# Attention stage of a two-layer transformer: eight PSUM banks dealt four, three, one, and softmax sums inverted in place

## The chip, the cores and the metric

The kernel runs on one core of a Trainium2 chip. The metric is the device time of one execution in microseconds (us), lower is better. The engines are PE (TensorE), DVE (VectorE), ACT (ScalarE), POOL (GpSimd) and SP (SyncE, here a DMA queue only).

## What is computed

Two transformer blocks one after the other on x of shape 2 x 1024 x 288 in float32, both modulated by a condition vector. The second has a mixture of four experts in place of the MLP. The part that the change touches is the attention, the same in both:

```
qkv = (h @ W_qkv + b_qkv)                      # 16 heads of 18
attn = softmax(q k^T * 18 ** -0.5, axis=-1)    # per batch and head 1024 x 1024
o = attn @ v
x = x + gate * (o @ W_proj + b_proj)
```

## The kernel before

Each layer is four stages, with a barrier of all engines between them: QKV projection (`qkv_stage`), attention (`attention_stage`), output projection, MLP. A stage is written engine by engine; every engine runs its own list in order, and semaphores alone tie the lists together. The order on each engine is therefore fixed by hand.

**QKV stage.** Four blocks of 512 tokens. q and k leave PSUM as a high and a low float32r part, and SP stores them to a scratch tensor in DRAM (line 478). ACT may overwrite a chunk's parts only when its earlier store has landed (the wait ahead of line 518). After the first batch's two blocks, SP waits for their stores, loads rows of ones (`load_ones`, line 425, two DMAs) and then the first group of heads back from the scratch (`load_group`, lines 417 and 419, 18 DMAs); only then does it go on with the stores of the second batch.

**Attention stage.** A group is four heads of one batch; 8 groups. A span is one half (512) of a group's queries; 16 spans. A span takes 8 steps, one for each 128 keys, so 128 steps in all. Keys and queries lie with 54 rows (18 dimensions in three combinations of high and low parts) at partition 0 and at partition 64. Two more rows hold ones on the key side and the negated row maximum (high and low part) on the query side, so that the score matmul subtracts the maximum by itself.

What PE does in a step (line 907 on): four score matmuls (`score`, line 881), one for each head, keys x queries, 512 columns; between them four halves of two maximum units (`max_half`, line 848); then `weigh` of the step before (line 892), which multiplies the exponentials with V. V has a column of ones, so row 18 of each head's 32 output rows is the sum of exponentials.

A maximum unit is 128 queries of one head against all 1024 keys: two matmuls into two banks, then one DVE reduction over 1024 columns (`reduce`, line 785). 16 units make a span. Units run 22 ahead of the steps (`AHEAD`): 22 units come before step 0, then two in every step, so that the last 11 steps (117 to 127) have none. Once a span's maxima are there, PE transposes them (`turn`, line 858), DVE copies the rows out in two parts (lines 795, 797) and SP writes them into the query tile by four DMAs (line 706).

The eight PSUM banks are dealt so: three for scores, two pairs for the ring that maxima, turns and spreads share, one for the output. The rules that follow from it:

```
if HG * st + n >= 3:
    pe.wait_ge(exp_done, HG * st + n - 2)
...
if ring >= 2:
    pe.wait_ge(ring_read, ring - 1)
```

**End of a span.** ACT copies the output to OZ (`finish`, line 763). SP moves the four sum rows to a 128 x 16 tile (line 715), DVE inverts them (`recip`, line 804, three steps after the span's end), SP moves them back to rows (line 719), PE spreads each over its head's 32 partitions by a matmul with the 0/1 matrix `sel` (`spread`, line 867, six steps after the span's end), and DVE multiplies (`divide`, line 810). POOL loads later groups (`load_group`) into three slots in turn.

## Time and profile before

| | |
|---|---|
| median of 3 runs | 1790.68 us (1785.48 to 1794.25) |
| the profiled execution | 1787.09 us, span 1785.3 us |
| busy, share of the span: PE, DVE, ACT, POOL | 89%, 65%, 46%, 16% |
| busy, PE weight loads | 56% |
| mean granted TensorE clock | 0.934 |
| attention stages, from barrier to last division | 125.5 to 533.6 us and 794.8 to 1215.3 us |

A busy PE is not a PE at its peak, since matmuls are pipelined and their ends are modelled. The granted clock is given as a share of 2.4 GHz: 1.00 or 0.50 (1.2 GHz). The times of the trace are counted from the start of the span.

### The profile page before, as it was taken

The numbers are of one execution on the slowest core, as the hardware profiler recorded it, in microseconds if no ns is written. First come the engines' busy times: TensorE is split into PE (matmuls) and PEld (weight loads), VectorE is DVE, ScalarE is ACT, GpSimd is POOL, SyncE is SP. The second block draws the span as 40 slices with busy tenths as digits, with TensorE's granted clock in tenths as the row PEclk, the third lists the DMA queues.
The fourth block names the chain that finished last, engine by engine and source line by source line (L and its number), as shares of the span: only waits on it lengthen the run. The fifth ranks groups of instructions, "written<-read, shape, count | busy, mean of one in ns | idle before, by whom it ended". The sixth has DMA issues, their size and how long they took to land. (4 is left out here: it accounts for less than half of the span.)

```text
span 1785.3 us, 25087 instructions
## 1 busy us (share of the span) xinstructions
PE 1582.0 (89%) x9016; PEld 999.5 (56%) x9016; DVE 1167.6 (65%) x1617; ACT 818.2 (46%) x1478; POOL 284.2 (16%) x337
## 2 busy tenths in 40 slices
PE   4858999999978898858999999987689999899998
PEld 1643333333326797643333333325479889789997
DVE  3628888888816354628888888805475665755554
ACT  0522777777764322532777777752422122222221
POOL 1014222220004000114222220004040220500000
PEclk9876999999999899986999999968799999999999
DMA  6365222220002000355222220002020010100000
GB/s 171 109 167 69 42 42 42 42 41 3 2 3 69 29 0 0 110 168 68 42 42 42 42 43 2 2 1 71 22 72 0 23 47 0 46 0 0 8 19 26
DMA packets 61129, 77.20 MB, mean 43 GB/s; under 512 B 29066, under 2 KB 41420, under 8 KB 61024
## 3 DMA queue, kind: packets, MB, share of 16 engines
q1 hardware_dynamic: 46264, 51.32, 10.2%
q0 software_dynamic: 14784, 24.82, 9.1%
q8 instruction: 49, 0.80, 0.2%
q14 instruction: 32, 0.26, 0.1%
HBM read 53.59 MB, written 21.23 MB: 42 GB/s over the span
## 5 line engine op out<-in xcount | busy, mean ns | idle before, releaser
L785 DVE TENSOR_REDUCE att_neg_max<-att_for_max 128x1 f32<-128x1024 f32 x512 | 603.3, 1220 | 97.5 <-PE att_for_max L848 95.5
L770 ACT ACTIVATE att_probs<-att_scores 128x512 f32<-128x512 f32 x1024 | 532.9, 604 | 263.0 <-PE att_scores L881 262.9
L892 PE MATMUL att_out<-att_probs,V 128*32 128x512 f32 x2048 | 282.1, 624 | 0.0
L881 PE MATMUL att_scores<-att_QS,att_KS 56*128 56x512 f32 x640 | 237.7, 462 | 32.6 <-ACT att_probs L770 32.6
L848 PE MATMUL att_for_max<-att_KS,att_QS 54*128 54x512 f32 x640 | 243.7, 464 | 0.0
L881 PEld LDWEIGHTS att_scores<-att_QS,att_KS 56*128 56x128 f32 x640 | 105.3, 189 | 218.5 <-ACT att_probs L770 169.8
L1297 DVE CAST mlp_hidden_parts<-heads_out 128x512 fp32r<-128x512 f32 x180 | 87.7, 487 | 195.6 <-ACT heads_out L1273 194.7
L1338 PE MATMUL mlp_hidden<-hT,w_parts 128*128 (+1 forms) x756 | 193.5, 401 | 12.8 <-POOLq L1257 8.2
L1273 ACT ACTIVATE heads_out<-mlp_hidden,b 128x512 f32<-128x512 f32 x108 | 74.4, 689 | 268.2 <-PE mlp_hidden L1338 268.2
L1349 PE MATMUL mlp_y<-w_parts,mlp_hidden_parts 128*128 128x288 f32 x1296 | 187.6, 297 | 9.6 <-DVE mlp_hidden_parts L1299 9.5
L848 PE MATMUL att_for_max<-KS,QS 54*128 54x512 f32 x384 | 164.2, 530 | 35.9 <-DMA att_KS<-ones_rows 27.5
L1349 PEld LDWEIGHTS mlp_y<-w_parts,mlp_hidden_parts 128*128 128x128 f32 x1296 | 181.1, 189 | 20.5 <-DVE mlp_hidden_parts L1299 8.3
L1338 PEld LDWEIGHTS mlp_hidden<-hT,w_parts 128*128 128x128 f32 (+1 forms) x756 | 141.3, 193 | 39.9 <-issue 13.4
L1299 DVE TENSOR_TENSOR mlp_hidden_parts<-heads_out,mlp_hidden_parts 128x512 fp32r<-128x512 f32 x180 | 154.9, 861 | 6.2
L881 PE MATMUL att_scores<-QS,KS 56*128 56x512 f32 x384 | 146.0, 456 | 14.3 <-ACT att_probs L770 14.3
L1273 ACT ACTIVATE heads_out<-mlp_hidden,mlp_b 128x512 f32<-128x512 f32 x72 | 49.6, 688 | 190.1 <-PE mlp_hidden L1338 187.3
L881 PEld LDWEIGHTS att_scores<-QS,KS 56*128 56x128 f32 x384 | 66.9, 190 | 117.1 <-ACT att_probs L770 91.6
L1349 PE MATMUL mlp_y<-mlp_w_parts,mlp_hidden_parts 128*128 128x288 f32 x864 | 124.8, 296 | 4.5 <-DVE mlp_hidden_parts L1299 4.5
L1338 PE MATMUL mlp_hidden<-hT,mlp_w_parts 128*128 (+1 forms) x504 | 128.0, 398 | 0.0
L1349 PEld LDWEIGHTS mlp_y<-mlp_w_parts,mlp_hidden_parts 128*128 128x128 f32 x864 | 121.3, 189 | 11.1 <-issue 4.3
L848 PEld LDWEIGHTS att_for_max<-att_KS,att_QS 54*128 54x128 f32 x640 | 105.6, 184 | 11.2 <-DVE heads_out L810 5.8
L848 PEld LDWEIGHTS att_for_max<-KS,QS 54*128 54x128 f32 x384 | 71.4, 218 | 68.6 <-DVE att_neg_max L785 37.1
(128 smaller groups left out, 1422.7 us busy)
## 6 DMA issues: line engine op xcount, KB each, us to landing
qk_halves<-qkv_qk_parts SPq DMA_DIRECT2D x40, 288.0 KB
att_QS<-qk_halves POOLq DMA_DIRECT2D x120, 72.0 KB, 4.7
att_KS<-qk_halves POOLq DMA_DIRECT2D x60, 144.0 KB, 4.9
heads_out<-in_L_cond_w_dram SPq DMA_DIRECT2D x9, 432.0 KB
qk_halves<-qkv_qk_parts SPq DMA_DIRECT2D x16, 216.0 KB
QS<-qk_halves POOLq DMA_DIRECT2D x48, 72.0 KB
KS<-qk_halves POOLq DMA_DIRECT2D x24, 144.0 KB
heads_out<-in_L_cond_w_dram SPq DMA_DIRECT2D x6, 576.0 KB
```

The source lines that it names most:

```text
L770: nc.scalar.activation(PR[st % 2][:, j, :], psS[(HG * st + n) % 3][:], ACT.Exp, scale=SCALE).then_inc(exp_done, 1)
L785: nc.vector.tensor_reduce(negm[half][:, c:c + 1], psM[ring % 2][:].rearrange("p a n -> p (a n)"), AX_X, ALU.max, negate=True).then_inc(rin ...
L848: last = nc.tensor.matmul(psM[ring % 2][:, keys, :], QS[s][rows, half, p, t * P:(t + 1) * P], KS[s][rows, p, keys * BLK:(keys + 1) * BLK], ...
L881: nc.tensor.matmul(psS[(HG * st + n) % 3][:], KS[g % SLOTS][rows, p, k * P:(k + 1) * P], QS[g % SLOTS][rows, half, p, :], start=True, stop ...
L892: last = nc.tensor.matmul(psO[32 * j:32 * j + 32, :], T.V[:, g, k, 32 * j:32 * j + 32], PR[st % 2][:, j, :], start=(k == 0), stop=(k == KT ...
L1273: nc.scalar.activation(g32[f % RING][:], psH[f % RING][:], ACT.Gelu_apprx_tanh, bias=b1[s][:, f:f + 1]).then_inc(gelu_ready, 1)
L1297: nc.vector.tensor_copy(hp[f % RING][:, 0, :], g32[f % RING][:]).then_inc(hi_ready, 1)
L1299: nc.vector.tensor_tensor(hp[f % RING][:, 1, :], g32[f % RING][:], hp[f % RING][:, 0, :].bitcast(F32), ALU.subtract).then_inc(parts_ready, 1)
L1338: last = nc.tensor.matmul(psH[f % RING][:], w1[s][0:rows, ws, f * P:(f + 1) * P], T.hT[0:rows, hs, ds(i * BLK, BLK)], start=(n == 0), stop ...
L1349: last = nc.tensor.matmul(psY[t][:, 0:C], hp[f % RING][:, hpart, t * P:(t + 1) * P], w2[s][:, wpart, f, :], start=(f == 0 and n == 0), sto ...
```

## The change

1. **Banks.** Four banks for scores, one for each head; three single banks for the ring; one for the output. A score waits for the exponential of the same head in the step before. A maximum unit is two fills of one bank each, each reduced by itself (128 x 512) into `part_max`; `combine` takes the smaller of the two negated maxima, once in a span. Each kind of use of the ring now has its own semaphore.
2. **Sums.** PE spreads the sums straight from OZ (`sel` picks row 18 of each head), two steps after the span's end instead of six; DVE inverts the whole 128 x 512 in PSUM (`invert`); POOL multiplies OZ with the inverse, except in the last span, where DVE does. The DMAs of lines 715 and 719 are gone.
3. **Maxima as rows.** One part instead of two: 55 rows instead of 56, one copy by ACT instead of two operations by DVE, two DMAs instead of four.
4. **Ones and the first group.** POOL fills all of the key tiles with ones by memset before their loads. The first group is loaded by POOL's queue, not by SP's. In the attention stage POOL waits for the first rows of maxima before it loads group 2.
5. In steps without maxima the heads go in the order 0, 1, 2, 3.

```diff
-def load_ones(sp, T, K, sem):
-
-    for i in range(2):
-        sp.dma_start(K[i * LANES + ROWS:i * LANES + ROWS + 2, :, :].bitcast(F32), T.ones_rows[:]).then_inc(sem, 16)
...
-                if b == 0:
-
-                    for c in range(QK_CHUNKS):
-                        sp.wait_ge(stored[c], 16 * pieces[c] * (HALVES + 1))
-                    sp.wait_ge(v_filled, 4)
-                    load_ones(sp, T, T.KS0, group_in)
-                    load_group(sp, T, 0, T.QS0, T.KS0, group_in)
-            sp.wait_ge(group_in, LOADS + 32)
...
-            nc.gpsimd.memset(T.ones_rows[:], 1.0).then_inc(v_filled, 1)
+            nc.gpsimd.memset(T.KS0[:].bitcast(F32), 1.0).then_inc(v_filled, 1)
...
+            for c in range(QK_CHUNKS):
+                pool.wait_ge(stored[c], 16 * pieces[c] * (HALVES + 1))
+            load_group(pool, T, 0, T.QS0, T.KS0, group_in)
+            pool.wait_ge(group_in, LOADS)
...
-HEAD_ORDER = (0, 2, 1, 3)
-TURN_LEAD, COPY_LAG, RECIP_LAG, SPREAD_LAG = 3, 1, 3, 6
+TURN_LEAD, COPY_LAG, SPREAD_LAG = 3, 1, 2
+RING = 3
...
+    return (0, 2, 1, 3) if units_of(st) else (0, 1, 2, 3)
...
-        psS = banks("scores", 3)
-        psM = banks("for_max", 2, 2)
+        psS = banks("scores", HG)
+        psM = banks("for_max", RING)
...
+            for s in range(1, SLOTS):
+                nc.gpsimd.memset(KS[s][:].bitcast(F32), 1.0).then_inc(ones_set, 1)
+            pool.wait_ge(ones_set, SLOTS - 1)
+            load(1)
+            pool.wait_ge(m_loaded[0], 32)
+            load(2)
...
+            for span in range(SPANS - 1):
+                g, half = divmod(span, HALVES)
+                pool.wait_ge(spread_read, span + 1)
+                nc.gpsimd.tensor_tensor(T.O[:, g, half * BLK:(half + 1) * BLK], OZ[half][:], IV[half][:], ALU.mult
+                                        ).then_inc(o_ready, 1)
...
+            def rows_out(span):
+                act.wait_ge(turn_ready, span + 1)
+                if span:
+                    act.wait_ge(m_loaded[(span - 1) % HALVES], 32 * ((span - 1) // HALVES + 1))
+                nc.scalar.activation(mrow[:], psM[turns[span] % RING][0:UNITS, 0:P], ACT.Copy).then_inc(turn_read, 1)
...
-                dve.wait_ge(ring_ready, ring + 1)
-                nc.vector.tensor_reduce(negm[half][:, c:c + 1], psM[ring % 2][:].rearrange("p a n -> p (a n)"),
-                                        AX_X, ALU.max, negate=True).then_inc(ring_read, 1)
...
+                n = 2 * q + keys
+                dve.wait_ge(fill_ready, n + 1)
+                nc.vector.tensor_reduce(part_max[half][:, c, keys:keys + 1], psM[fills[q, keys] % RING][:], AX_X, ALU.max,
+                                        negate=True).then_inc(fill_read, 1)
+                if q >= UNITS and q % UNITS == 0 and keys == 0:
+                    combine(q // UNITS - 1)
+
+            def invert(span):
+                dve.wait_ge(spread_ready, span + 1)
+                if span >= HALVES:
+                    dve.wait_ge(o_ready, span - HALVES + 1)
+                nc.vector.reciprocal(IV[span % HALVES][:], psM[spreads[span] % RING][:]).then_inc(spread_read, 1)
...
+            def ring_free(place):
+
+                if place >= RING:
+                    pe.wait_ge(*read_by[place - RING])
...
+                pe.wait_ge(oz_ready, span + 1)
+                ring_free(place)
+                nc.tensor.matmul(psM[place % RING][:], T.sel[:], OZ[span % HALVES][:], start=True, stop=True).then_inc(spread_ready, 1)
...
-                if HG * st + n >= 3:
-                    pe.wait_ge(exp_done, HG * st + n - 2)
-                rows = slice(i * LANES, i * LANES + ROWS + 2)
...
+                if st:
+                    pe.wait_ge(exp_done, HG * (st - 1) + n + 1)
+                rows = slice(i * LANES, i * LANES + ROWS + 1)
```

How the change moves DVE's list, in the attention stage from one span's rows of maxima to the next. Before (`CAST` and the first `TENSOR_TENSOR` are the rows of maxima, the last one the division):

```order
101 L785 TENSOR_REDUCE att_neg_max<-att_for_max 128x1 x12
102 L804 RECIPROCAL att_inverse<-att_sums 128x16
103 L785 TENSOR_REDUCE att_neg_max<-att_for_max 128x1 x4
104 L795 CAST att_neg_max_rows<-att_for_max 16x128
105 L797 TENSOR_TENSOR att_neg_max_rows<-att_for_max,att_neg_max_rows 16x128
106 L785 TENSOR_REDUCE att_neg_max<-att_for_max 128x1 x2
107 L810 TENSOR_TENSOR heads_out<-att_OZ,att_for_max 128x512
```

Sixteen long reductions in a span stood around an inversion of 16 columns and a division. The same place after the change:

```order
98 L781 TENSOR_REDUCE att_neg_max<-att_neg_max_parts 128x16
99 L789 TENSOR_REDUCE att_neg_max_parts<-att_for_max 128x1 x23
100 L798 RECIPROCAL att_inverse_all<-att_for_max 128x512
101 L789 TENSOR_REDUCE att_neg_max_parts<-att_for_max 128x1 x9
102 L781 TENSOR_REDUCE att_neg_max<-att_neg_max_parts 128x16
```

Now 32 short reductions stand around an inversion of 512 columns, which reads the ring.

PE's list after the change, where the first sums of the stage are spread (`L870` is weigh, `L859` a score, `L833` a fill):

```order
144 L859 MATMUL att_scores<-QS_0,KS_0 128x512
145 L833 MATMUL att_for_max<-att_KS,att_QS 128x512
146 L870 MATMUL att_out<-att_probs,V 32x512 x4
147 L848 MATMUL att_for_max<-att_OZ,sel 128x512
148 L859 MATMUL att_scores<-QS_0,KS_0 128x512
149 L833 MATMUL att_for_max<-att_KS,att_QS 128x512
```

The spread stands at the end of the second step after the span's end, with scores and fills of the next step right behind it; before the change it stood four steps later in the same position.

## Rows read from the trace of the kernel before

**Rows 1.** timeline, one step: start us, us, engine, line, what, count, [idle before]
```profile
442.66 0.49 PE L881 MATMUL att_scores<-QS,KS 56*128 56x512 f32 x1
...
443.00 0.70 PE L848 MATMUL att_for_max<-KS,QS 54*128 54x512 f32 x2
...
443.25 2.06 ACT L770 ACTIVATE att_probs<-att_scores 128x512 f32<-128x512 f32 x4 [0.59 <-PE att_scores L881]
...
443.46 2.35 DVE L785 TENSOR_REDUCE att_neg_max<-att_for_max 128x1 f32<-128x1024 f32 x2 [0.30 <-PE att_for_max L848]
...
443.90 0.49 PE L881 MATMUL att_scores<-QS,KS 56*128 56x512 f32 x1 [0.20 <-ACT att_probs L770]
...
444.32 1.07 PE L892 MATMUL att_out<-att_probs,V 128*32 128x512 f32 x8
...
445.32 0.49 PE L881 MATMUL att_scores<-QS,KS 56*128 56x512 f32 x1
```

**Rows 2.** groups by line and shape, DVE: busy us, mean ns | idle
```profile
L785 DVE TENSOR_REDUCE att_neg_max<-att_for_max 128x1 f32<-128x1024 f32 x512 | 603.3, 1220 | 97.5 <-PE att_for_max L848 95.5
...
L804 DVE RECIPROCAL att_inverse<-att_sums 128x16 f32<-128x16 f32 x32 | 7.8, 244 | 30.8 <-DMA att_sums<-att_OZ 30.8
...
L311 DVE RECIPROCAL qkv_rstd<-qkv_std 128x4 f32<-128x4 f32 x8 | 1.4, 171 | 0.5 <-ACT qkv_std L346 0.5
...
L1125 DVE TENSOR_REDUCE proj_den<-proj_ex 128x16 f32<-128x64 f32 x1 | 0.2, 219 | 0.0
```

**Rows 3.** timeline, spread of the inverses and the division behind it
```profile
453.52 1.13 PE L867 MATMUL att_for_max<-att_inverse_rows,sel 128*128 128x512 f32 x2
...
454.69 0.69 DVE L810 TENSOR_TENSOR heads_out<-att_OZ,att_for_max 128x512 f32<-128x512 f32 x1 [0.38 <-PE att_for_max L867]
```

**Rows 4.** timeline, end of the first QKV stage: SP's queue, ACT and PE
```profile
88.10 1.35 SPq L425 DMA_DIRECT2D KS<-ones_rows  x2
...
97.43 21.84 SPq L478 DMA_DIRECT2D qk_halves<-qkv_qk_parts  x22
...
107.14 0.69 ACT L518 ACTIVATE qkv_qk_parts<-qkv_qk,qkv_b_qk 126x512 fp32r<-126x512 f32 x1 [8.37 <-DMA qk_halves<-qkv_qk_parts]
...
108.67 6.09 PE L581 MATMUL qkv_qk<-qkv_hT_parts,qkv_wqkv_parts 128*126 128x512 f32 x14 [3.21 <-DVE qkv_qk_parts L544]
```

**Rows 5.** timeline, first attention stage, barrier to first score
```profile
125.49 2.46 SPq L425 DMA_DIRECT2D att_KS<-ones_rows  x4
...
132.89 1.22 PE L848 MATMUL att_for_max<-KS,QS 54*128 54x512 f32 x4 [14.07 <-DMA att_KS<-ones_rows]
...
136.68 2.36 DVE L785 TENSOR_REDUCE att_neg_max<-att_for_max 128x1 f32<-128x1024 f32 x2 [0.18 <-PE att_for_max L848]
...
161.51 0.62 PE L881 MATMUL att_scores<-QS,KS 56*128 56x512 f32 x1
```

**Rows 6.** timeline, steps without maxima, end of layer 0's stage, layer 1's
```profile
516.54 2.07 ACT L770 ACTIVATE att_probs<-att_scores 128x512 f32<-128x512 f32 x4 [0.60 <-PE att_scores L881]
...
526.19 0.60 ACT L763 ACTIVATE att_OZ<-att_out 128x512 f32<-128x512 f32 x1 [1.19 <-PE att_out L892]
...
532.87 0.69 DVE L810 TENSOR_TENSOR heads_out<-att_OZ,att_for_max 128x512 f32<-128x512 f32 x1 [3.96 <-PE att_for_max L867]
...
1193.93 1.94 PE L892 MATMUL att_out<-att_probs,V 128*32 128x512 f32 x8
...
1198.06 1.94 PE L892 MATMUL att_out<-att_probs,V 128*32 128x512 f32 x8
```

**Rows 7.** windows: us, busy PE, PEld, DVE, ACT, POOL, PEclk, DMA, GB/s
```profile
107.00:108.00 1.00, 0.00 (x0) 0.00 (x0) 0.14 (x1) 0.69 (x1) 0.00 (x0) 0.75 0.59 229
114.00:116.00 2.00, 2.00 (x14) 1.78 (x13) 0.49 (x2) 0.69 (x1) 0.00 (x0) 0.92 0.73 253
779.00:781.00 2.00, 1.73 (x5) 1.38 (x6) 0.97 (x2) 0.69 (x1) 0.00 (x0) 0.73 0.65 244
783.00:785.00 2.00, 2.00 (x12) 1.53 (x11) 0.75 (x1) 1.31 (x2) 0.00 (x0) 0.92 0.74 259
```

More of the change, by code:

```diff
@@ L729, in _ @@
             sp.dma_start(T.wp[D:D + 1, 0, 0, :], row(W.b_proj, 1)).then_inc(wp_in, 16)
-            for span in range(SPANS):
-                if span:
-                    turn_sums(span - 1)
-                if span + 1 < SPANS:
-                    store_max(span + 1)
-            turn_sums(SPANS - 1)
-            for half in range(HALVES):
-                sp.wait_ge(inv_in[half], 16 * GROUPS)
+            for span in range(1, SPANS):
+                store_max(span)
             sp.wait_ge(wp_in, 16 * (H + 1))
@@ L825, in _ @@
-                if (span := span_behind(st, SPREAD_LAG)) is not None:
-                    divide(span)
-            recip(SPANS - 1)
-            divide(SPANS - 1)
+                    for keys in range(HALVES):
+                        reduce(q, keys)
+                if units_of(st) and units_of(st)[-1] == SPANS * UNITS - 1:
+                    combine(SPANS - 1)
+                if (span := span_behind(st, SPREAD_LAG)) is not None:
+                    invert(span)
+            half = HALVES - 1
@@ L841, in max_half, with fill @@
+            def fill(q, keys):
                 g, half, i, p, t = unit_at(q)
                 s = g % SLOTS
-                if keys == 0:
-                    if q % (HALVES * UNITS) == 0 and g:
-                        pe.wait_ge(loaded[s], ((g - (0 if s else SLOTS)) // SLOTS + 1) * LOADS)
-                    ring_free()
+                place = fills[q, keys]
+                if q % (HALVES * UNITS) == 0 and g and keys == 0:
+                    pe.wait_ge(loaded[s], ((g - (0 if s else SLOTS)) // SLOTS + 1) * LOADS)
+                ring_free(place)
@@ L847, in max_half @@
                 rows = slice(i * LANES, i * LANES + ROWS)
-                last = nc.tensor.matmul(psM[ring % 2][:, keys, :], QS[s][rows, half, p, t * P:(t + 1) * P],
-                                        KS[s][rows, p, keys * BLK:(keys + 1) * BLK], start=True, stop=True)
-                if keys == 1:
-                    last.then_inc(ring_ready, 1)
-                    ring += 1
-            def turn(span):
-                nonlocal ring
-                ring_free()
-                pe.wait_ge(ring_read, maxima[span])
-                nc.tensor.transpose(psM[ring % 2][0:UNITS, 0, 0:P], negm[span % HALVES][:], T.ident[:]
-                                    ).then_inc(ring_ready, 1)
-                ring += 1
@@ L862, in spread @@
-            def spread(span):
-                nonlocal ring
-                g, half = divmod(span, HALVES)
-                pe.wait_ge(inv_in[half], 16 * g + 16)
-                ring_free()
-                nc.tensor.matmul(psM[ring % 2][:, 0, :], T.sel[:], RR[half][:], start=True, stop=True
-                                 ).then_inc(ring_ready, 1)
-                ring += 1
+                nc.tensor.matmul(psM[place % RING][:], QS[s][rows, half, p, t * P:(t + 1) * P],
+                                 KS[s][rows, p, keys * BLK:(keys + 1) * BLK], start=True, stop=True
+                                 ).then_inc(fill_ready, 1)
```

209 lines of the change are left out of this document (84 added, 125 removed).

## The prediction

> **What bounds the kernel now.** The busy table names no bound for the attention stages, so I read one step in the timeline and followed who waits for whom. A score starts at 442.66; ACT takes it up at 443.25, 0.59 us later; the fourth score, which needs the bank of the first, starts at 443.90, 0.65 later; `weigh` at 444.32, 0.42 later; and after 1.00 us of it the next step's first score at 445.32 [rows 1]. The sum, 2.66 us, is the step. It is a loop between PE and ACT over three score banks: ACT works 2.06 of it and DVE 2.35, both with a rest before [rows 1]. Once a span there is more: the spread of the inverses keeps PE for 1.06 us (1.13 for both its instructions, the next one starts a little before its end) and reaches DVE 1.17 after its start [rows 3].
>
> **The change, part by part.** The sum is made against the profiled execution, 1787.1 us, which lies 3.6 us under the median of the three runs.
>
> *Score banks.* With four banks the wait of the fourth score is gone: it asks for an exponential of the step before, long done. What is late next is the ring of maxima, which shrinks from four banks to three and is read in halves. A reduction over 64 columns takes 219 ns and one over 1024 takes 1220 [rows 2], so a column costs 1.04 ns and 512 of them 0.69 us. Two long ones take 2.36 for 2.44 of busy time [rows 5], so in a queue a reduction advances DVE by 0.61. Follow the fourth fill of a step: it starts when the first fill of the step has been read. Behind it PE does `weigh`, 0.42 + 1.00, and can fill nothing. The three waiting fills last DVE 3 x 0.61 = 1.83 us from about 0.1 ahead of that moment; the next step's first fill starts at 1.42 and is read from 1.42 + 0.50 on (the second unit's last half of rows 1 starts at the earliest at 443.00 and DVE at 443.46, 0.46; ACT needs 0.59; I take 0.50). Its reduction, 0.69 + 0.06 for the signal, lets the next fourth fill go: 1.42 + 0.50 + 0.75 = 2.67 us. So the new loop, PE to DVE and back over three banks, is as long as the one removed. Gain: 0. With 0.46 and 0.59 the step is 2.63 or 2.76; over the 206 steps with maxima and without a stall that is -8 to +19 us.
>
> *Inverting in place.* The inversion of 16 columns takes 244 ns, that of 4 columns 171 [rows 2], which is 6.1 ns a column: far from the 1.04 of a reduction. For 512 columns that gives 0.24 + 496 x 0.0061 = 3.3 us. The lower bound is an instruction at 1.04 ns a column, 0.69 us [rows 2, 3]. I take 3.3, since these are rows of the same operation. DVE has no 3.3 us to give: nothing is reduced meanwhile, the spread's bank is held, PE can place two more fills and then stands at the third with scores and `weigh` behind it. From the fourth fill of the step to the fourth of the next: `weigh` 1.42, spread to DVE 1.17, inversion 3.30, reduction and signal 0.75 = 6.64 in place of 2.67, so +3.97. Before, the spread cost PE 1.06. Net +2.9 for a span. The turn's bank is now read by ACT behind an exponential; the fill that needs that bank may wait 0 to 0.8 us, I take 0.4. Together 3.3 us for each of the 14 spans of a layer whose inversion meets steps with maxima: 28 x 3.3 = +92.4 us.
>
> The Trainium skill (VectorE: DVE Perf Modes, section "First, the fixed hardware budget") says that the reciprocal is an iterative divide with a repeat count of 8. At that page's 0.96 GHz this would be 8.3 ns a column and some 4.4 us for the inversion, an estimate from the page; the sum would then end 31 us higher. The rows, at 6.1 ns, speak for less.
>
> *Work that costs nothing.* POOL's multiplication, some 1.2 us or even twice that, is needed only two spans later, when OZ is used again. POOL's loads stand behind it, but each group is needed more than a span later. The five DMAs that leave a span (two turns of sums, two rows of maxima, of four, and in the first span the ones) were off the path, except at the start and the end. ACT's copy of the rows takes what DVE's two did, in an engine with 0.6 us of rest in a step; its cover stands as long as ACT rests.
>
> *Steps without maxima*, 11 in each layer. ACT sets off every 2.66 us there too, with 0.60 of rest [rows 6]: the same loop over three banks. Now the bound is ACT's 2.06 or PE's own string, 0.42 + 1.00 and three gaps of up to 0.34 (442.66 to 443.00 [rows 1]), at most 2.44. I take 2.25: 22 x -0.42 = -9.2 us; bounds -4.8 and -13.
>
> *End of a stage.* From the last copy at 526.19 to the end of the division, 533.56, are 7.4 us with two DMA turns in it [rows 6]. Now: copy and signal 0.65, spread 1.17, inversion 3.3, multiplication 0.7 to 0.9 = 5.9. Two stages: -2.9 us.
>
> *Start of a stage.* PE waited for the ones from the barrier at 125.49 to 132.89, and the first score came at 161.51 [rows 5]: 36.0 us. Now nothing is waited for. The first reduction can start some 0.8 us in, and the last fill ahead of step 0 goes when 41 of the 44 have been read, 41 x 0.61 + 0.75: first score at about 26.4. The rows of maxima need two DMAs, issued by 24, and hide in it. Two stages: -19.3 us.
>
> *End of the QKV stage.* SP stands in the first group's load from 88.10 until it stores again at 97.43; ACT waits 8.37 us for such a store, PE then 3.21, and PE's clock falls [rows 4, 7]. With the loads in POOL's queue the stores start 8 to 9 us earlier, but both share the DMA engines. The wait is worth between 3 us (PE's part) and 8 us; I take 4.5, nearer to PE's. Two layers: -9.0 us.
>
> Sum: 92.4 - 9.2 - 2.9 - 19.3 - 9.0 = +52.0, which gives 1839.1 us.
>
> *The clock.* In the stall PE stands for about 2.9 us (from the second fill of the step, some 3.1 after the fourth, to the third at 6.0). Such a stand came before a fall in both QKV stages. In the first PE stood for 3.2 us up to 108.67 [rows 4]; the granted clock had fallen from 1.00 to 0.50 by then, and by the 0.92 of the window from 114 it came back at 114.3. In the second the windows put the fall at 779.9 and the return at 783.3 [rows 7]. That is 5.6 and 3.4 us of work at 1.2 GHz, 4.5 in the mean. A step at 1.2 GHz without maxima is 4.13 us (1193.93 to 1198.06) against 2.66 [rows 6], so 35% of such time is lost: 1.6 us for each of 28 stalls, +45 us. **Forecast: 1839 + 45 = 1884 us.**
>
> **The rivals.**
>
> A. *Stalls without a fall of the clock.* Against it speak the two falls above; for it, that a stand of 2.9 us is a little shorter than the 3.2 of rows 4. 1839 us.
>
> B. *A dearer inversion*, 4.4 us, because a column read from PSUM or in a long row takes more than the two short rows show, the mechanism that the skill's page would have too. 28 x 1.1 + 2: 1917 us.
>
> C. *A clock that comes back late.* In layer 1 it fell in steps without maxima and stayed low through them [rows 6]. If a third of each span, 8 us, runs at 1.2 GHz, that is 2.8 instead of 1.6: 1884 + 34 = 1918 us.
>
> D. *A cheap inversion, and faster than before.* If 512 columns cost 0.69 us, 2.6 less, the 30 inversions on the path give back 78 us, and with no stall the clock has no reason to fall: 1839 - 78 = 1761 us. This side begins where an inversion costs less than 3.3 - 52/30 = 1.6 us. Against it: 6.1 ns a column in the only rows of the operation.
>
> E. *The loop over three banks is shorter than I make it.* If DVE's own 4 x 0.61 = 2.43 sets the step, 206 steps give back 49 us, and without a fall of the clock the stalls are just paid for: 1839 - 49 = 1790 us. It needs matmul results read 0.25 us after their start, which no row shows.
>
> **How the numbers follow.** Forecast 0.58, A 0.16, B 0.08, C 0.08, D 0.07, E 0.03. The forecast's own bounds, mainly the step (-8, +19), the clock (3.4 and 5.6 us: -11, +11) and the QKV stages (-7, +3), are some 1865 to 1910. The range reaches down over A with its lower bounds and up over B and C: 1822 to 1940 us, which leaves out D, E and the ends. A measurement of this kernel can tell about 0.5% from no change. Faster by more than that is D, 0.07; within it E, and little of anything else, 0.04; slower 0.89.
>
> **What the profile after would show.** Right: `invert` with 28 times about 3.3 us, PE idle behind it at a fill; steps with maxima at 2.67 us; 128x512 reductions of 0.69; PE's waits on ACT gone, waits on DVE in their place; first score 26 us after the barrier; PEclk at 0.50 behind most inversions. Wrong if the inversion is far from 3.3 us, if PEclk stays at 1.00 in the spans, or if steps between two stalls take 2.4 us or less.

## The result and the profile after

The changed kernel takes 1879.74 us (median of 4 runs, 1874.45 to 1908.69) against 1788.08 us (1781.14 to 1794.25) for the kernel before on the same chip: a ratio of 1.052, 95% interval 1.047 to 1.057. It is slower by 5%. One of its four executions, that of 1908.69 us, ran at a lower mean granted clock (0.897, the others 0.914 to 0.929) and is left out of the ratio. The forecast was 1884 us, the range 1822 to 1940. The profiled execution took 1874.45 us with a span of 1872.7 us, 87.4 us more than before.

DVE's group that answers to [rows 2], and the groups of fills on PE (by line and shape):

```profile
L789 DVE TENSOR_REDUCE att_neg_max_parts<-att_for_max 128x1 f32<-128x512 f32 x1024 | 636.8, 681 | 108.8 <-PE att_for_max L833 107.0
L833 PE MATMUL att_for_max<-att_KS,att_QS 54*128 54x512 f32 x640 | 256.0, 479 | 71.6 <-DVE att_inverse_all L798 51.0
L833 PE MATMUL att_for_max<-KS,QS 54*128 54x512 f32 x384 | 172.9, 563 | 41.9 <-DVE att_inverse_all L798 20.5
```

PE's waits on DVE's inversion are new and large: 51.0 + 20.5 = 71.5 us, which is 28 times some 2.55. Between two stalls the step looks like this (timeline; it answers to [rows 1]):

```profile
450.43 0.49 PE L859 MATMUL att_scores<-att_QS,att_KS 55*128 55x512 f32 x1
450.99 2.48 DVE L789 TENSOR_REDUCE att_neg_max_parts<-att_for_max 128x1 f32<-128x512 f32 x4 [0.24 <-PE att_for_max L833]
451.02 2.06 ACT L769 ACTIVATE att_probs<-att_scores 128x512 f32<-128x512 f32 x4 [0.66 <-PE att_scores L859]
451.74 0.18 PEld L833 LDWEIGHTS att_for_max<-KS,QS 54*128 54x128 f32 x1 [0.55 <-DVE att_neg_max_parts L789]
451.74 0.50 PE L833 MATMUL att_for_max<-KS,QS 54*128 54x512 f32 x1
452.17 1.07 PE L870 MATMUL att_out<-att_probs,V 128*32 128x512 f32 x8
453.17 0.49 PE L859 MATMUL att_scores<-att_QS,att_KS 55*128 55x512 f32 x1
```

The step is 453.17 - 450.43 = 2.74 us, not 2.66, and no score matmul waits for ACT in it. DVE works 2.48 us and then waits 0.24 for a fill; the weights of the fourth fill wait 0.55 for a reduction of DVE. Now the stall, once a span (timeline, same columns):

```profile
457.20 0.49 PE L833 MATMUL att_for_max<-KS,QS 54*128 54x512 f32 x1
457.63 1.06 PE L870 MATMUL att_out<-att_probs,V 128*32 128x512 f32 x8
458.62 1.13 PE L848 MATMUL att_for_max<-att_OZ,sel 128*128 128x512 f32 x2
459.79 3.36 DVE L798 RECIPROCAL att_inverse_all<-att_for_max 128x512 f32<-128x512 f32 x1 [0.85 <-PE att_for_max L848]
463.20 0.50 PE L833 MATMUL att_for_max<-KS,QS 54*128 54x512 f32 x1 [2.56 <-DVE att_inverse_all L798]
463.74 0.49 PE L833 MATMUL att_for_max<-KS,QS 54*128 54x512 f32 x1
467.36 1.73 PE L870 MATMUL att_out<-att_probs,V 128*32 128x512 f32 x8
487.08 3.36 DVE L798 RECIPROCAL att_inverse_all<-att_for_max 128x512 f32<-128x512 f32 x1 [0.84 <-PE att_for_max L848]
```

From the fourth fill at 457.20 to the next fourth fill at 463.74 are 6.54 us. The `weigh` of the next step takes 1.73 where the one at 457.63 took 1.06: the clock has fallen. The windows show it (us, busy PE, PEld, DVE, ACT, POOL, PEclk, DMA, GB/s):

```profile
463.00:465.00 2.00, 1.76 (x11) 0.53 (x11) 2.00 (x5) 0.60 (x1) 1.28 (x1) 1.00 0.00 0
465.00:467.00 2.00, 2.00 (x12) 1.33 (x8) 1.58 (x3) 1.08 (x3) 0.00 (x0) 0.58 0.00 0
467.00:469.00 2.00, 2.00 (x10) 0.20 (x8) 1.38 (x3) 0.98 (x3) 0.00 (x0) 0.56 0.00 0
469.00:471.00 2.00, 1.88 (x16) 1.01 (x16) 1.42 (x4) 1.39 (x3) 0.00 (x0) 1.00 0.00 0
```

PE stands from about 460.6 to 463.2, works again at 2.4 GHz, and only some 2 us later, at 465.3, is granted 1.2 GHz, until 468.8: 3.4 us. The next inversion stands at 487.08, 27.3 us behind the one at 459.79; before, a span was 22.7 us. Such a fall stands behind all ten inversions between 295 and 545 us, and again in layer 1; the three falls before them last 7 to 10 us. It does not stand behind every stall: after the inversions at 241.03 and 903.29, with the same stand of 2.55 us, the clock stays up, and these two spans take 26.2 us.

Start and end of the first attention stage (they answer to [rows 5, 6]):

```profile
122.92 3.54 POOL L727 MEMSET att_KS<- 128x2048 f32 x2 [22.55 <-POOLq L107]
...
149.47 0.62 PE L859 MATMUL att_scores<-QS,KS 55*128 55x512 f32 x1
...
577.01 0.60 ACT L755 ACTIVATE att_OZ<-att_out 128x512 f32<-128x512 f32 x1 [1.18 <-PE att_out L870]
578.82 3.36 DVE L798 RECIPROCAL att_inverse_all<-att_for_max 128x512 f32<-128x512 f32 x1 [10.47 <-PE att_for_max L848]
582.21 0.69 DVE L815 TENSOR_TENSOR heads_out<-att_OZ,att_inverse_all 128x512 f32<-128x512 f32 x1
```

**Where the 87.4 us are.** I cut both traces at the first score, the last fill and the next stage's first matmul. Up to the first score (from the end of the stage before, in layer 1) the changed kernel is 12.0 and 9.8 us ahead. From the first score to the last fill it takes 399.1 and 395.7 us instead of 330.4 and 330.0: +134.4. From the last fill to the next stage it takes 35.4 and 36.6 us instead of 42.7 and 55.9: -26.6. The sum is +85.9; the rest, 1.5 us, lies outside of these stretches. The experiments divide the 134.4.

### The profile page after: what moved, and what is told of

It reads as the page before. It is cut to its first block and busy times, and to the rows that moved or that the text cites. A ratio compares the mean times of both kernels' runs of the same rounds, so it can differ in the third digit from the quotient of the medians.

```text
span 1872.7 us, 25481 instructions
## 1 busy us (share of the span) xinstructions
PE 1635.1 (87%) x9016; PEld 1019.1 (54%) x9016; DVE 1267.8 (68%) x2067; ACT 824.0 (44%) x1510; POOL 348.2 (19%) x403
## 5 line engine op out<-in xcount | busy, mean ns | idle before, releaser
L789 DVE TENSOR_REDUCE att_neg_max_parts<-att_for_max 128x1 f32<-128x512 f32 x1024 | 636.8, 681 | 108.8 <-PE att_for_max L833 107.0
L833 PE MATMUL att_for_max<-att_KS,att_QS 54*128 54x512 f32 x640 | 256.0, 479 | 71.6 <-DVE att_inverse_all L798 51.0
L870 PE MATMUL att_out<-att_probs,V 128*32 128x512 f32 x2048 | 296.2, 653 | 2.5 <-ACT att_probs L769 1.4
L859 PE MATMUL att_scores<-att_QS,att_KS 55*128 55x512 f32 x640 | 212.7, 457 | 0.0
L833 PE MATMUL att_for_max<-KS,QS 54*128 54x512 f32 x384 | 172.9, 563 | 41.9 <-DVE att_inverse_all L798 20.5
L833 PEld LDWEIGHTS att_for_max<-att_KS,att_QS 54*128 54x128 f32 x640 | 113.3, 196 | 147.1 <-DVE att_neg_max_parts L789 67.2
L859 PEld LDWEIGHTS att_scores<-att_QS,att_KS 55*128 55x128 f32 x640 | 109.3, 196 | 146.7 <-ACT att_probs L769 81.5
L798 DVE RECIPROCAL att_inverse_all<-att_for_max 128x512 f32<-128x512 f32 x32 | 107.4, 3357 | 74.8 <-PE att_for_max L848 74.8
L741 POOL TENSOR_TENSOR heads_out<-att_OZ,att_inverse_all 128x512 f32<-128x512 f32 x30 | 38.2, 1273 | 544.5 <-DVE att_inverse_all L798 544.5
L833 PEld LDWEIGHTS att_for_max<-KS,QS 54*128 54x128 f32 x384 | 78.0, 221 | 104.1 <-DVE att_neg_max_parts L789 59.4
L859 PE MATMUL att_scores<-QS,KS 55*128 55x512 f32 x384 | 134.4, 462 | 0.0
```

What stands on the lines that cost most here:

```text
L741: nc.gpsimd.tensor_tensor(T.O[:, g, half * BLK:(half + 1) * BLK], OZ[half][:], IV[half][:], ALU.mult).then_inc(o_ready, 1)
L789: nc.vector.tensor_reduce(part_max[half][:, c, keys:keys + 1], psM[fills[q, keys] % RING][:], AX_X, ALU.max, negate=True).then_inc(fill_re ...
L798: nc.vector.reciprocal(IV[span % HALVES][:], psM[spreads[span] % RING][:]).then_inc(spread_read, 1)
L833: nc.tensor.matmul(psM[place % RING][:], QS[s][rows, half, p, t * P:(t + 1) * P], KS[s][rows, p, keys * BLK:(keys + 1) * BLK], start=True, ...
L859: nc.tensor.matmul(psS[n][:], KS[g % SLOTS][rows, p, k * P:(k + 1) * P], QS[g % SLOTS][rows, half, p, :], start=True, stop=True).then_inc( ...
L870: last = nc.tensor.matmul(psO[32 * j:32 * j + 32, :], T.V[:, g, k, 32 * j:32 * j + 32], PR[st % 2][:, j, :], start=(k == 0), stop=(k == KT ...
```

## The experiments

Theory (or theory 1): the 512-column inversion stands on DVE between fills and costs its length; PE's stand then costs clock. Rivals: the new deal of banks or the spread from the output costs; the clock is worth far more or nothing. Ratios are to the kernel before on the same chip. In the trace I compare the 14 spans between first score and last fill of each layer, for short "the steady part": 330.4 and 330.0 us before, 399.1 and 395.7 changed.

### e1: the sums handled as before

```diff
-                nc.vector.reciprocal(IV[span % HALVES][:], psM[spreads[span] % RING][:]).then_inc(spread_read, 1)
+                nc.vector.reciprocal(inv[half][:], sums[half][:]).then_inc(inv_ready[half], 1)
...
+                nc.vector.tensor_tensor(T.O[:, g, half * BLK:(half + 1) * BLK], OZ[half][:],
+                                        psM[spreads[span] % RING][:], ALU.mult).then_inc(spread_read, 1)
...
-                nc.tensor.matmul(psM[place % RING][:], T.sel[:], OZ[span % HALVES][:], start=True, stop=True)
+                nc.tensor.matmul(psM[place % RING][:], T.sel[:], RR[span % HALVES][:], start=True, stop=True)
```

> The changed kernel with the handling of the sums as it was before: SyncE's DMAs turn the four rows of sums to 128x16 and back, DVE inverts 16 columns (244 ns) and divides 512 columns (about 0.7 us), the spread comes six steps after the span. Four score banks and three single maxima banks, the memsets and the start stay as changed. Theory 1 (the inversion of 512 columns, 3.36 us on DVE, and the clock that falls in its stall are the cost): a span goes from 27.3 us to about 8 x 2.73 + 1.4 = 23.2, no fall of the clock in steady spans, 28 spans x 4.1 = -115, so about 1765 (1755 to 1785), below the kernel before by what the start saves. Rival (the new bank deal costs, by the loop over three single banks): a span stays above 25 us and the time above 1810.

1766.15 us (1764.29 to 1772.08), ratio 0.986 (0.979 to 0.994). One span is 23.58 us, and from the second span of each stage on the clock stays at 2.4 GHz in the steady part. Theory 1 gave 1765. The rest of the change is thus worth more than it costs; handling the sums by an inversion in place turns it into a loss.

### e2: sixteen columns inverted

```diff
-                nc.vector.reciprocal(IV[span % HALVES][:], psM[spreads[span] % RING][:]).then_inc(spread_read, 1)
+                nc.vector.reciprocal(IV[span % HALVES][:, 0:16], psM[spreads[span] % RING][:, 0:16]).then_inc(spread_read, 1)
```

> The changed kernel with DVE inverting only the first 16 of the 512 columns (the other columns of the inverse stay at one, so the division is left out for them); every wait, the spread by PE, POOL's multiplication and its store stay. Theory 1: the stall at the third fill goes from 2.56 us to nothing, a span is 8 x 2.73 + about 1.1 (spread and turn) = 22.9, the clock stays up, 28 x -4.4 = -123, so about 1757 (1745 to 1775). Rival (the spread by PE from the output, its wait for the copy and POOL's multiplication next to DVE carry a good part): a span of 25 us or more, above 1815.

The other 496 columns of the inverse stay at one, set once by POOL, so this kernel leaves most of the division out; every wait, the spread and POOL's multiplication stay.

1755.76 us (1755.47 to 1756.36), ratio 0.981 (0.974 to 0.989), 1.2 us off the forecast. The inversion and the two times that PE weighs after it (timeline):

```profile
418.50 0.26 DVE L802 RECIPROCAL att_inverse_all<-att_for_max 128x16 f32<-128x16 f32 x1 [0.84 <-PE att_for_max L852]
420.13 1.06 PE L874 MATMUL att_out<-att_probs,V 128*32 128x512 f32 x8
422.87 1.07 PE L874 MATMUL att_out<-att_probs,V 128*32 128x512 f32 x8
```

With 0.26 us for the inversion, `weigh` follows `weigh` at 2.74 again. The steady part is 343.6 us in both layers: 26.9 us in all over the kernel before. That is what the bank deal, the ring's loop and the turn's bank cost, where I had 11 (0 for the deal, 0.4 a span for the turn). The 206 steps, 0.08 us longer each, are 16 of it; the rest was not taken apart. A span is 23.45 us; of that, 8 x 2.74 = 21.9 is steps.

### e3: every inversion twice

```diff
+                nc.vector.reciprocal(IVX[:], psM[spreads[span] % RING][:]).then_inc(again, 1)
                 nc.vector.reciprocal(IV[span % HALVES][:], psM[spreads[span] % RING][:]).then_inc(spread_read, 1)
```

> The changed kernel with each inversion done twice from the same bank. Theory 1 (DVE's inversion is on the path in full): each span gets longer by the second inversion, 3.36 us, x 28 = +94, and the low clock lasts longer or starts earlier, up to 0.5 us more a span: 1975 (1960 to 1990). Rival (part of the inversion was hidden beside PE, and the clock's fall is worth more than thought): less than +80, or over +115.

1999.8 us (1997.75 to 2011.48), ratio 1.119 (1.110 to 1.129): +120 us over the changed kernel, above the 94 to 108 of theory 1 and in the rival's "over +115". The steady part is 459.5 and 459.4 us, 4.4 a span more. Timeline and windows:

```profile
436.72 3.36 DVE L802 RECIPROCAL att_inverse_again<-att_for_max 128x512 f32<-128x512 f32 x1 [0.85 <-PE att_for_max L853]
439.99 3.29 DVE L803 RECIPROCAL att_inverse_all<-att_for_max 128x512 f32<-128x512 f32 x1
...
440.00:444.00 4.00, 0.66 (x3) 0.40 (x3) 4.00 (x4) 0.00 (x0) 0.63 (x1) 0.50 0.00 0
444.00:448.00 4.00, 4.00 (x18) 1.52 (x16) 2.28 (x5) 1.23 (x3) 0.64 (x1) 0.50 0.00 0
```

The second inversion comes 3.27 us behind the first and is on the path in full. The remaining 1.2 us I put down to the clock: now it is down for 7 to 14 us of a span, part of it while PE stands, where it costs nothing. So the inversion is on the path in full, as the theory has it, and on the clock the rival was right: I gave it at most 0.5 us.

### e4: nine matmuls in the stall

```diff
+                    if n == 2 and span_behind(st - 1, SPREAD_LAG) is not None and units:
+                        busy(st, 9)
...
+                for _ in range(count):
+                    nc.tensor.matmul(psS[HG - 1][:], QS[g % SLOTS][LANES:LANES + ROWS, half, 0, 0:P],
+                                     KS[g % SLOTS][LANES:LANES + ROWS, 0, 0:BLK], start=True, stop=True)
```

> The changed kernel with nine added matmuls of 512 columns into the free fourth score bank, issued where PE stalls for the inversion (after the third score of the step behind the spread); their result is overwritten and not used. They take about 9 x 0.22 = 2.0 us of a stall of 2.56. Theory: the low clock costs 1.1 to 1.3 us a span (27.3 less 26.15 for 8 x 2.73 + 4.3); with PE busy in the stall the clock stays up and a span takes about 26.2: 28 x -1.1 = -32, about 1848 (1840 to 1860). Rival 1 (the clock falls all the same, or its fall is covered by the time DVE takes): no change, 1880, or slower by the added matmuls, up to 1890. Rival 2 (the whole excess over theory is clock): below 1830.

1867.83 us (1866.23 to 1870.93), ratio 1.044 (1.036 to 1.052): 12 us less than the changed kernel, whose ratio has an interval of 1.047 to 1.057, so the gain is not clear of noise. It lies between theory and rival 1. In the two traces the steady parts differ by 1.0 us only: some falls are gone and others last twice as long. The single spans tell more than the mean. Here are the inversions that begin and end four of them (timeline of DVE):

```profile
374.71 3.36 DVE L798 RECIPROCAL att_inverse_all<-att_for_max 128x512 f32<-128x512 f32 x1 [0.85 <-PE att_for_max L848]
400.90 3.36 DVE L798 RECIPROCAL att_inverse_all<-att_for_max 128x512 f32<-128x512 f32 x1 [0.85 <-PE att_for_max L848]
428.31 3.36 DVE L798 RECIPROCAL att_inverse_all<-att_for_max 128x512 f32<-128x512 f32 x1 [0.85 <-PE att_for_max L848]
455.82 3.36 DVE L798 RECIPROCAL att_inverse_all<-att_for_max 128x512 f32<-128x512 f32 x1 [0.85 <-PE att_for_max L848]
484.64 3.36 DVE L798 RECIPROCAL att_inverse_all<-att_for_max 128x512 f32<-128x512 f32 x1 [0.85 <-PE att_for_max L848]
```

Behind 374.71 the clock stays up, and the span takes 26.19 us. Behind 400.90 and 428.31 it is down for 3.4 us: 27.41 and 27.51. Behind 455.82 it is down for 6.8: 28.82. So a fall costs 1.2 to 1.3 us for 3.4 us at 1.2 GHz, near the 35% of the prediction, and 26.2 is the span without it. But falls came behind 5 of the 9 inversions from 319.99 to 539.50, although PE stood for only 0.5 us, and it stood as long in the four without a fall.

### e10 and e12: the stall filled, in two ways

e10 is e4 with `busy(st, 11)`. e12 fills the stall with the spread's matrix on the output, 128 rows in place of 54:

```diff
+                for columns in (BLK, BLK, BLK // 2):
+                    nc.tensor.matmul(psS[HG - 1][:, 0:columns], T.sel[:], OZ[span % HALVES][:, 0:columns],
+                                     start=True, stop=True)
```

> e4_busy_stall with eleven added matmuls of 512 columns in the stall in place of nine. In e4 PE still idled 0.46 us before the third fill, and the clock fell in about half of the spans: a span without a fall took 26.2 us, one with 3.5 us at 1.2 GHz 27.4, one with 7 us 28.6. Theory (idle PE in the stall is what the clock answers to; with the rest of it filled the clock stays up in all): 26.2 us in every span, -32 against the changed kernel, about 1848. Rival (what PE does in the stall does not decide; the clock falls in as many spans as in e4): 1866 to 1870; a chip that falls in all spans: 1885.

> The changed kernel with the stall filled by matmuls that use all 128 rows of the array (the matrix of the spread on the output, two of 512 columns and one of 256, some 2.65 us in all) in place of the eleven on 54 rows of e10. In e10 PE was busy through the stall (idle before the fills under 0.1 us a span) and the clock fell in nearly every span all the same, right behind the added matmuls. Theory 1 (idle columns don't decide by themselves, how much of the array works does: PE on 54 rows counts for less than the pairs of a score and a fill side by side): with all rows in work the clock stays up in most spans, 26.2 us a span, about 1848. Theory 2 (it is something else that the stall brings, such as the two engines DVE and PE at work together, or the missing score and fill pairs): the clock falls as in e10, 27.4 us a span, about 1870 to 1885.

e10: 1862.69 us (1845.41 to 1871.02), ratio 1.040 (1.033 to 1.047). The four executions lie far apart: 1845.41 and 1854.74 near the 1848 of its theory, 1870.64 and 1871.02 near the 1866 to 1870 of its rival. Only the one of 1870.64 us has a trace. It has a fall in nearly every span, behind a stretch in which PE stood for less than 0.1 us, so that the theory fails for this execution; that the faster two had fewer is likely by their mean granted clock (0.945 for 0.934), but no trace shows it (windows, columns as above):

```profile
458.00:460.00 2.00, 2.00 (x10) 1.62 (x9) 2.00 (x1) 1.10 (x3) 0.00 (x0) 1.00 0.00 0
460.00:462.00 2.00, 1.96 (x9) 0.59 (x12) 2.00 (x4) 0.60 (x1) 1.27 (x1) 0.83 0.00 0
462.00:464.00 2.00, 2.00 (x12) 0.55 (x6) 0.73 (x2) 0.00 (x0) 0.00 (x0) 0.50 0.00 0
```

e12: 1838.78 us (1836.38 to 1840.87), ratio 1.032 (1.029 to 1.035): as theory 1 has it, and 9 us better than its number. All 26 spans from an inversion in the steady part to the next take 26.2 us. The same place in a span, timeline and windows:

```profile
423.51 2.42 PE L867 MATMUL att_scores<-att_OZ,sel 128*128 128x512 f32 x6
426.13 0.50 PE L833 MATMUL att_for_max<-att_KS,att_QS 54*128 54x512 f32 x1 [0.20 <-DVE att_inverse_all L798]
...
423.00:425.00 2.00, 2.00 (x9) 0.91 (x6) 2.00 (x1) 1.57 (x3) 0.00 (x0) 1.00 1.01 113
425.00:427.00 2.00, 1.75 (x7) 0.65 (x5) 2.00 (x3) 0.30 (x1) 0.84 (x1) 1.00 0.55 80
427.00:429.00 2.00, 2.00 (x16) 0.85 (x15) 1.75 (x4) 0.61 (x2) 0.43 (x1) 1.00 0.00 0
```

Here PE stands a little, 0.20 us, more than in e10, and the clock stays up. e10 and e12 ran on different chips, so the chip is one more difference between them. The stall behind DVE's inversion is untouched, so its price and the clock's are now apart. The steady part of e12 is 382.2 and 380.5 us: 32.0 less than in the changed kernel, which is the clock (it is low for 21 us of it, where the changed kernel has 119); and 75.5 more than in e2, which is the inversion (2.70 a span). 26.9 + 75.5 + 32.0 = 134.4.

### e5, e6, e7, e11: the banks and the place of `weigh`

All four are e1 with another deal or order. e5 gives three banks to scores and four to maxima. e6 is e5 with `weigh` ahead of the fourth score; e7 is e1 (four and three) with it. e11 is e6, but in the first `weigh` of a span the old place stays (the lines of e11 against the changed kernel that bear on banks and order):

```diff
-RING = 3
+RING = 4
+SCORE_BANKS = 3
...
+                early = st and len(units) and st % KT != 1
                 for n in range(HG):
+                    if n == 3 and early:
+                        weigh(st - 1)
                     score(st, n)
                     if units:
                         fill(units[n // 2], n % 2)
-                if st:
+                if st and not early:
                     weigh(st - 1)
```

> e1_dma_sums with the eight banks dealt as three for scores and four single ones for maxima; the order on PE is unchanged. Steady spans of e1 and of the run with 16 inverted columns take 23.58 and 23.45 us, 8 steps of 2.73 and about 1.6, against 22.69 = 8 x 2.66 + 1.4 before. Theory (three single maxima banks bind the steady step: PE's gap while it weighs, first fill, reduction, fourth fill; with a fourth bank this loop is open and the loop PE to ACT over three score banks binds again): a step of 2.66, a span of about 22.8, 28 x -0.8 = -22, about 1745 (1735 to 1755). Rival (the step is bound by DVE's reductions of 0.62 us and their hand-over, or by PE itself, not by the number of banks): no change, 1766; or slower, if three score banks with single maxima banks bind more than before: over 1772.

> e5 with one thing more: PE weighs (the eight 128x512 matmuls on the probabilities of the step before) ahead of the fourth score and fill and no more behind them. Theory (what leaves DVE idle in each step is that PE gives it no fill for the 1.0 us of weighing with only two or three banks full ahead; with the weighing inside the row of fills DVE has three full banks for it): the step falls to DVE's four reductions, 2.48 us, a span to 8 x 2.48 + 1.5 = 21.3, 28 x -2.3 against e1 = -64, about 1702 (1690 to 1730). Rival (the loop score, exponential, weighing, score, which now closes in one step, binds: 0.6 + 0.65 + 1.0 and the fills between): a step of 2.66 or more, 1745 or slower.

> e1_dma_sums (four score banks, three maxima banks) with the weighing ahead of the fourth score. Theory as for e6: three full banks of 0.62 us cover a weighing of 1.0 us, so the step is 2.48 to 2.55 us also with three banks: about 1705 to 1725. Rival (the ring of three binds in another place, the fill behind the weighing waits for a reduction): 2.6 to 2.73, 1740 to 1770.

> e6_three_four_weigh, but in the one step of a span in which PE's weighing waits for ACT's copy of the output (the first weighing of a span) it stands behind the fourth score and fill again. In e6 PE and DVE idle there 0.47 and 0.68 us. Theory: that wait goes behind the fills and costs 0.1 to 0.2 instead of 0.5: a span of 22.0 instead of 22.3, 28 x -0.3 = -8, about 1735. Rival (the step behind then has no score ahead for ACT, and the wait returns there): no change, 1743, or up to 1750.

| kernel | median us | ratio, interval | a span, us | steady part, us | last fill to next stage, us |
|---|---|---|---|---|---|
| e1 | 1766.15 | 0.986 (0.979 to 0.994) | 23.58 | 344.3, 344.4 | 37.5, 37.1 |
| e5 | 1761.97 | 0.989 (0.984 to 0.994) | 22.79 | 331.6, 332.1 | 43.2, 42.8 |
| e6 | 1742.80 | 0.979 (0.974 to 0.985) | 22.30 | 326.7, 326.0 | 42.1, 41.8 |
| e7 | 1780.29 | 0.998 (0.996 to 1.000) | 24.05 | 351.2, 350.3 | 36.5, 36.1 |
| e11 | 1719.71 | 0.963 (0.958 to 0.969) | 21.59 | 315.4, 316.2 | 42.2, 41.7 |

e5, one step (timeline):

```profile
330.34 1.06 PE L892 MATMUL att_out<-att_probs,V 128*32 128x512 f32 x8
332.57 0.50 PE L881 MATMUL att_scores<-att_QS,att_KS 55*128 55x512 f32 x1 [0.29 <-ACT att_probs L787]
333.00 1.06 PE L892 MATMUL att_out<-att_probs,V 128*32 128x512 f32 x8
```

A step of 2.66 with PE released by ACT: the loop of [rows 1] is back as forecast, and the ring of maxima no longer binds. The span gains 0.8 us, but the forecast of 1745 was missed: three score banks bind again in the steps without maxima, and the last column gives back 5.7 us a stage. In the two profiled executions 18 us are left of it, in the medians 4; the intervals of e1 and e5 overlap, so their order in time is not settled, only the steps are.

e6 and e7 missed their forecasts of 1702 and 1705 to 1725; e7 is even slower than e1, beyond its rival's 1740 to 1770. In e7 the step is 2.74 as in e1: with three banks the fill ahead of `weigh` waits for a reduction, `weigh` follows, and the fill behind it comes too late for DVE, in the one place of `weigh` as in the other. What is new is that `weigh`, which once a span waits for ACT's copy of the output, now holds a fill as well. The same wait is in e6 (timeline):

```profile
331.93 1.06 PE L892 MATMUL att_out<-att_probs,V 128*32 128x512 f32 x8 [0.47 <-ACT att_OZ L773]
333.50 2.48 DVE L807 TENSOR_REDUCE att_neg_max_parts<-att_for_max 128x1 f32<-128x512 f32 x4 [0.68 <-PE att_for_max L855]
```

e11 takes that wait out of the row of fills, which I put at 0.3 us a span, or 1735 us; it was 0.71, about the 0.68 that DVE waited there in e6. It is the fastest kernel here, 1719.71 us (1717.77 to 1726.35), and faster than the kernel before and the changed one. One of its steps (timeline):

```profile
330.34 1.07 PE L892 MATMUL att_out<-att_probs,V 128*32 128x512 f32 x8
332.51 0.50 PE L881 MATMUL att_scores<-att_QS,att_KS 55*128 55x512 f32 x1 [0.21 <-ACT att_probs L787]
332.95 1.06 PE L892 MATMUL att_out<-att_probs,V 128*32 128x512 f32 x8
```

The step is 2.61 us, not DVE's 2.48: the score ahead of `weigh` waits for the exponential of the score behind the last `weigh`, the rival of e6's expectation, at a smaller size than I gave it.

### e8: POOL inverts

```diff
+                nc.scalar.activation(IV[span % HALVES][:], psM[spreads[span] % RING][:], ACT.Copy).then_inc(spread_read, 1)
...
+                nc.gpsimd.tensor_tensor(IV[half][:], IV[half][:], minus_one[:], ALU.pow).then_inc(inverted, 1)
```

> The changed kernel with the inversion taken off DVE: ACT copies the spread sums to SBUF (0.6 us, in its idle 0.75 us of a step) and so frees the bank, POOL raises them to the power of minus one and multiplies; the last span is inverted by DVE as before. No DMA turns. Theory 1 (it is the seat on DVE between bank and fills that costs, not the inversion as such): as with 16 inverted columns, a span of about 23.5 us, no fall of the clock, 1756 to 1770, as long as POOL needs under 20 us for a span's 512 columns. Rival 1 (POOL's power takes over 20 us a span, and the outputs wait for it): over 1800. Rival 2 (POOL's work slows DVE's or ACT's): reductions longer than 684 ns, 1775 to 1800.

3715.45 us (3713.79 to 3716.26), ratio 2.082. Rival 1, far beyond its bound:

```profile
L745 POOL TENSOR_TENSOR att_inverse_all<-att_inverse_all,att_minus_one 128x512 f32<-128x512 f32 x30 | 2465.0, 82166 | 45.2 <-ACT att_inverse_all L773 45.0
```

One power of 128x512 takes 82 us on POOL, against DVE's 3.36 for the reciprocal. The run says nothing on theory 1, since POOL became the bound.

### e9: the start alone, on the kernel before

```diff
-            nc.gpsimd.memset(T.ones_rows[:], 1.0).then_inc(v_filled, 1)
+            nc.gpsimd.memset(T.KS0[:].bitcast(F32), 1.0).then_inc(v_filled, 1)
...
+            load_group(pool, T, 0, T.QS0, T.KS0, group_in)
...
-            pe.wait_ge(ones_in, 32 * (SLOTS - 1))
```

> The kernel before with the changed start alone: POOL sets the rows of ones by a memset of each key buffer, and issues the loads of the first group in the QKV stage from its own queue (SyncE issued them, and the loads of rows of ones, before). Banks, order, two rows per maximum and the sums stay as before. Theory (the terms of the prediction for the end of the QKV stage, -4.5 forecast and -2.6 seen a layer, and for the part of the start of the attention stage that the loads of ones cost): the QKV stage ends 2.5 us earlier in layer 0 and about 2.5 in layer 1, and the first fill comes 2 to 6 us earlier in each: -9 to -17 in all, a ratio of 0.990 to 0.995. Rival (the saving in the start came from the single maxima banks and the shorter turn of the maxima, not from the loads): less than -6, a ratio over 0.9965.

1761.49 us (1755.78 to 1777.08), ratio 0.989 (0.983 to 0.994). The first attention stage begins to fill at once (timeline; before, the first fill stood at 132.89 [rows 5]):

```profile
123.79 3.54 POOL L731 MEMSET att_KS<- 128x2048 f32 x2 [22.49 <-POOLq L107]
124.01 1.23 PE L841 MATMUL att_for_max<-KS,QS 54*128 54x512 f32 x4 [6.66 <-PEq L107]
```

The first score comes 9.1 us earlier in layer 0, and in layer 1 8.2 earlier from the stage before: 17.3 us, at the edge of the -9 to -17 expected. The span is 25.7 us shorter than that of before. The other 8 are a gain of 13.3 at the end of layer 1's stage (42.6 us here, 55.9 in the profiled execution of before, in which the clock was down from 1172.5 to 1220.2; the slow `weigh`s of [rows 6] lie in it) less some 5 us scattered over the rest. So long a fall, 48 us, came in no other trace here at that place but e8's, and the kernel before ranges from 1773 to 1800 us over its runs. It has one trace only: whether that fall is chance or belongs to its start is open, since the medians, too, differ by more than 17 us, by 25 (11 to 30 by the interval).

## Why the prediction was right, point by point

- **Inverting in place.** The price by rows of the same operation held: 3357 ns measured for 3.3 us, and between 16 columns (0.26 in e2) and 512 it is 6.24 ns a column, for 6.1. The fourth fill to fourth fill is 6.54 us for 6.64. Net of the spread the term was +2.9 a span, 81 us; e12 less e2 gives 75.5. The Trainium skill (VectorE: DVE Perf Modes, section "First, the fixed hardware budget") gives the reciprocal a repeat count of 8; taken as 8 cycles a column at that page's 0.96 GHz this would have been 4.4 us, an estimate from the page. The measured 3.36 us decides for the rows. Rival B's 4.4 us goes with it: read from PSUM and in a long row, a column costs 6.24 ns, hardly more than in the short rows.
- **Score banks: gain 0.** This is the term that was most mis-sized, with the right mechanism. The ring's loop came out at 2.74 us for 2.67, inside its bounds of 2.63 to 2.76, but with the turn's bank (0.4 us forecast; the fill at 473.35 waits 0.41 for ACT's copy of the rows) and what else the boundary costs, the deal takes 26.9 us (e2 less before) where the step and the turn had 0 + 11. e5 shows the cause: with a fourth maxima bank the step is 2.66 again. DVE waits 0.24 us for a fill that I placed at +0.50; the first fill is read 0.56 us after its start (450.43 to 450.99).
- **The clock.** Forecast 1.6 us x 28 = 45; measured 32.0 (e12). The 35% is about right, by e4's spans. The low stretch was mostly 3.4 us where I took 4.5. The cause as I put it, PE standing, is not enough: see below. Rival A, no fall, was priced at 1839 us; e12 is that case at 1838.8, an agreement that owes as much to cancelling as the forecast's own (102.4 for 92.4 in the steady part, the rest 8 us better than the sum).
- **Steps without maxima and the end of a stage.** -9.2 and -2.9 were forecast. In layer 0 the time from last fill to next stage fell by 7.4 us for a forecast of 6; the end is 5.9 us as forecast (577.01 to 582.90). In layer 1 it fell by 19.3, of which 13.3, by e9's trace, are the long fall of the clock in the profiled execution of before. That part the sum did not have.
- **Start of a stage.** From the barrier to the first score are 26.55 us in layer 0 (149.47 - 122.92) for 26.4; the terms that the forecast names, 0.8 + 41 x 0.61 + 0.75, add up to 26.6. Both stages gave -18.6 for -19.3.
- **End of the QKV stage.** -9.0 forecast, -2.6 and -0.7 found: below the lower bound of 3 us a layer in both. PE's wait of 3.21 us before its q and k matmuls is gone, but a wait as long has come before its last v matmuls, behind DVE, which stands behind ACT, which still waits 4.61 for a store (timeline of the changed kernel):

```profile
110.06 0.69 ACT L508 ACTIVATE qkv_qk_parts<-qkv_qk,qkv_b_qk 126x512 fp32r<-126x512 f32 x1 [4.61 <-DMA qk_halves<-qkv_qk_parts]
...
114.72 3.73 PE L579 MATMUL qkv_v<-qkv_wqkv_parts,qkv_hT_parts 128*128 128x288 f32 x14 [3.24 <-DVE V L545]
```

In layer 1 that wait is 1.51. From 98 to 107 us the DMA engines are now 0.94 busy, 0.73 before: the stores start earlier, but beside the loads. The term was mis-sized because PE's part of the wait was taken as gone, where it moved.
- **The sum.** Steady part 137.4 forecast, 134.4 measured, by three errors that cancel: inversion and clock 18.5 us too dear (81 + 45 for 75.5 + 32.0), the deal 16 too cheap. Outside of it -40.4 forecast and -48.5 measured: 13.3 for the fall of the clock in before, less the 5.7 by which the QKV term was too good. That the total came out 4 us from the median is in part luck.

## What to carry to other kernels

Price an operation from rows of the same operation, by its slope: a reduction's 1.04 ns a column said nothing on a reciprocal's 6.2. Here DMA turns that nobody waited for were traded against 3.1 us more on the engine that empties a small ring of banks, and nearly all of it (2.7 a span, by e12 less e2) was lost, and the clock's part on top; the good parts of a change (here the start, 17 us by the traces of e9) are worth taking alone. Where a ring of banks binds, give it the bank, and keep waits for other engines out of the row of instructions that fills it: this alone took the ratio from 0.979 (e6) to 0.963 (e11), with intervals that do not meet.

## What the runs showed of the hardware that I had not expected

**A busy PE is not always granted 2.4 GHz.** In the traced execution of e10 PE worked through the stall on 54 rows of the array (busy 3.96 of the 4 us from 458 to 462) and the clock fell at 461.3 all the same; in e12 it worked on 128 rows, rested a little (busy 3.75 of the 4 us from 423 to 427), and the clock stayed up in every span. The two runs differ in rows, in the stationary matrix, in the number of passes (two per 512 columns in e12), in the chip and in when the added work ends, so which of these counts stays open. That the idle time in the stall alone does not decide is shown within single traces: with 2.55 us of it in the changed kernel and with 0.5 in e4 the clock falls behind some stalls and not behind others. The Trainium skill (TensorE: Matmul & The Clock Gate, section "What's actually happening") says that the clock gate goes by how busy PE has been recently. The busy share of the profile does not put these two runs in that order: it is the higher one, e10's, that comes with the fall.

**The fall can come late, and costs little.** Behind the ten inversions from 295 to 545 us in the changed kernel it began some 2 us after PE had resumed (465.3 for 463.2), so that it fell on full work; behind that of 182.96 it began at 185.4, while PE stood. In the changed kernel the price was 1.1 us a span, a quarter of the 4.6 us that a span got longer.

**POOL's power** takes 82.2 us for 128x512 (e8), 160 ns a column, where DVE's reciprocal of the same size takes 3.36.
